# Two attention stages rewritten: row-tiled scores, 32-column value weights, split projections interleaved with the units

## The diff under test

Weights and inputs of the projections are split into an fp32r high part (ScalarE) and an fp32r low part (VectorE, or GpSimd for the weights of the first attention); each projection is three fp32r products where it was one fp32 product. A unit now holds two heads of each of two groups. Its scores use the 32 rows of each head alone, without zeroed queries; in the causal stage the mask is put first, by two matmuls a unit. VectorE normalizes the weights ahead of the flips, ScalarE copies the flipped weights out (VectorE did), and the mixes take 32 columns of the values as weights and 128 columns of the flipped weights as data, so that the context comes out transposed and the context flips go. The projections of the next image are put into the units of this one, one job a unit, in bank 7. The image loops are unrolled. The weights of the dense block that follows are loaded in pieces, since their place in memory is now used during the attention.

```diff
+            for i in range(8):
+                pool.wait_ge(att["wh"], HEAD + i + 1)
+                nc.gpsimd.tensor_tensor(att_low[2][i], att_raw[2][i], att_high[i].bitcast(F32), ALU.subtract).then_inc(att["wl"], 1)
             attention(2)
...
+            def parted(high, low):
+                return [(high[0], high[1]), (high[0], low[1]), (low[0], high[1])]
-                def maps(b, w, bank):
-                    for g in range(NG):
-                        product(PS[:, bank + g // 2, PIX * (g % 2):PIX * (g % 2) + PIX],
-                                [(w(k, g), xnt[:, k, :]) for k in range(KC)]).then_inc(s["qk"], 1)
...
+                def maps(b, w, pair, bank):
+                    for h in range(2):
+                        g = 2 * pair + h
+                        last = product(PS[:, bank, PIX * h:PIX * h + PIX], [one for k in range(KC) for one in parted(
+                            (w(0, k, g), xnt[0][:, k, :]), (w(1, k, g), xnt[1][:, k, :]))])
+                    last.then_inc(s["qk"], 1)
...
                     w = P * keys(causal_, t)
-                    for h in range(HPG):
-                        out = two_banks(n)[:, h, 0:w]
-                        last = nc.tensor.matmul(out, qz[:, g, h, P * t:P * t + P], kT[:, g, 0:w], start=True, stop=not causal_)
-                        if causal_:
-                            last = nc.tensor.matmul(out[:, P * t:P * t + P], identb[:, :], causalb[:, :], start=False, stop=True)
+                    if causal_:
+                        for r in range(2):
+                            nc.tensor.matmul(two_banks(n)[:, 2 * r:2 * r + 2, P * t:P * t + P], identb[:, :],
+                                             causalb[:, :].unsqueeze(1).to_broadcast([P, 2, P]), start=True, stop=False, skip_group_check=True)
+                    for h in range(2):
+                        for r in range(2):
+                            g, q = head(n, 2 * r + h)
+                            rows = slice(HD * q, HD * q + HD)
+                            last = nc.tensor.matmul(two_banks(n)[:, 2 * r + h, 0:w], qT[b % 2][rows, g, P * t:P * t + P],
+                                                    kT[b % 2][rows, g, 0:w], start=not causal_, stop=True, skip_group_check=causal_)
...
                     if g == 0:
-                        pe.wait_ge(s["cn"], HEAD + 2 * b + t)
+                        pe.wait_ge(s["cl"], HEAD + 2 * b + t)
                     for f in range(2):
-                        pe.wait_ge(s["pt"], HEAD + 4 * NG * b + 2 * n + f + 1)
-                        for hh in range(2):
-                            c = HD * (HPG * g + 2 * f + hh)
-                            last = product(PS[:, 6, c:c + HD], [(PT[:, f, hh, j, :], V[:, j, c:c + HD])
-                                                                for j in range(keys(causal_, t))])
+                        pe.wait_ge(s["pt"], HEAD + 2 * u + f + 1)
+                        for j in range(keys(causal_, t)):
+                            for hh in range(2):
+                                group, q = head(n, 2 * hh + f)
+                                c = HD * (HPG * group + q)
+                                last = nc.tensor.matmul(PS[HD * q:HD * q + HD, 6, P * group:P * group + P], V[b % 2][:, j, c:c + HD],
+                                                        PT[:, f, hh, j, :], start=j == 0, stop=j == keys(causal_, t) - 1,
+                                                        tile_position=(0, HD * q))
...
+                    if n == 2 and nxt:
+                        pe.wait_ge(s["xl"], HEAD + 2 * b + 4)
+                        maps(b + 1, A["q"], 0, 7)
...
+                for u in range(UNITS * b0, end):
+                    b, n = u // UNITS, u % UNITS
+                    flips(u)
+                    if u + 2 < end:
+                        scores(u + 2)
+                    job(b, n)
+                    mixes(u)
+                    job_after(b, n)
...
+                def flipped(u):
+                    w = keys(causal_, u % UNITS // NG)
+                    for f in range(2):
+                        act.wait_ge(s["t"], HEAD + 2 * u + f + 1)
+                        src = PS[:, 4 + f, :].rearrange("p (h j n) -> p h j n", h=2, j=2)
+                        nc.scalar.activation(PT[:, f, :, 0:w, :], src[:, :, 0:w, :], ACT.Copy).then_inc(s["pt"], 1)
...
+                    flipped(u)
+                    if nxt and n in (0, 1):
+                        columns(b + 1, n, 7)
+                    if u + 2 < end:
+                        exps(u + 2)
...
+                def weights(u):
+                    n = u % UNITS
+                    w = P * keys(causal_, n // NG)
+                    dve.wait_ge(s["e"], HEAD + u + 1)
+                    own(v.reciprocal(slots_of(rinv, n), slots_of(sums, n)))
+                    for h in range(HPG):
+                        g, q = head(n, h)
+                        c = HEADS * (n // NG) + HPG * g + q
+                        ins = v.tensor_scalar(PR[:, n % 2, h, 0:w], PR[:, n % 2, h, 0:w], rinv[:, c:c + 1], None, ALU.mult)
...
+                for u in range(UNITS * b0, end):
+                    b, n = u // UNITS, u % UNITS
+                    if u + 1 < end:
+                        weights(u + 1)
+                    if n == 0 and b > b0:
+                        context_low(b - 1, 1)
+                    if n == NG:
+                        context_low(b, 0)
+                    if u + 2 < end:
+                        tops(u + 2)
+                    rest(b, n)
```

More of the change, by code:

```diff
@@ L124, in build @@
         HALF = 12288
-        WC = sb("WC", [P, 8192])
+        with ExitStack() as place:
+            WC = place.enter_context(nc.sbuf_tensor("WC", [P, 8192], F32))
+        WCR = sb("WCR", [P, 8192], F32R)
         R = sb("R", [P, NT, D])
         H = sb("H", [P, NT * D])
-        SC = sb("SC", [P, 5120])
+        with ExitStack() as place:
+            SC = place.enter_context(nc.sbuf_tensor("SC", [P, 5120], F32))
+        SCR = sb("SCR", [P, 5120], F32R)
         CST = sb("CST", [P, N_CONST])
@@ L313, in two_banks, with head, slots_of @@
             return PS[:, 2 * (n % 2):2 * (n % 2) + 2, :].rearrange("p b (h n) -> p (b h) n", h=2)
+        def head(n, slot):
+            pair, rows = n % NG // 2, n % 2
+            return 2 * pair + slot % 2, 2 * rows + slot // 2
+        def slots_of(ap, n):
+            pair, rows = n % NG // 2, n % 2
+            first = HEADS * (n // NG) + 2 * HPG * pair
+            both = ap[:, first:first + 2 * HPG].rearrange("p (h r) -> p r h", h=2)
+            return both[:, 2 * rows:2 * rows + 2, :]
         hidden_ps = {l: [PS[0:w, 4 + m, 0:(to - c) * P].rearrange("p (c n) -> p c n", n=P) for m, (w, c, to) in enumerate(EXP[l]["pieces"])]
@@ L398, in slots_in @@
                              allow_slow_non_contiguous=True).then_inc(rou["slots"], 16)
+            up = a["base_gu"].rearrange("(k p) n -> k p n", p=P)
+            sp.wait_ge(att["v"], HEAD + 2 * B)
+            for k in range(KC - 1):
+                sp.dma_start(base_gu[:, k, :], up[k]).then_inc(ld_base, 16)
+            sp.wait_ge(att["y"], HEAD + 2 * B)
+            sp.dma_start(base_gu[:, KC - 1, :], up[KC - 1]).then_inc(ld_base, 16)
             store_rows(2)
+            sp.wait_ge(att["res"], HEAD + NT)
+            sp.dma_start(OB[:, :], a["fb2"].partition_broadcast(P)).then_inc(ld_rows3, 16)
+            sp.dma_start(VB[:, :], a["bo3"].partition_broadcast(P)).then_inc(ld_rows3, 16)
             slots_in(2)
-            sp.wait_ge(tok_a, NT // 2)
-            sp.wait_ge(tok_d, NT // 2)
             experts(2)
@@ L654, in attention, with weights_in, rows_flip @@
                 causal_ = A["causal"]
-                pe.wait_ge(ld_a2 if l == 2 else ld_a3, 64)
+                b0 = B * AT[l]
+                end = UNITS * (b0 + B)
                 if causal_:
                     pe.wait_ge(made, 4)
-                def rows_flip(b, t, first=False):
+                def weights_in(parts):
+                    pe.wait_ge(s["wl"], HEAD + (8 if l == 2 else 8 + parts))
+                def rows_flip(b, t, bank):
                     pe.wait_ge(s["xn"], HEAD + 2 * b + t + 1)
[L662 to L665, removed]
@@ L682, in scores, with values @@
+                def values(b, t, bank):
+                    tok = slice(P * t, P * t + P)
+                    product(PS[:, bank, :], [one for k in range(KC) for one in parted(
+                        (xnt[0][:, k, tok], A["v"](0, k)), (xnt[1][:, k, tok], A["v"](1, k)))]).then_inc(s["v"], 1)
+                def scores(u):
+                    b, n = u // UNITS, u % UNITS
+                    t = n // NG
                     if n == 0:
-                        pe.wait_ge(s["qe"], HEAD + NG * b + NG)
@@ L734, in project @@
[L734 to L761, removed]
-                    b = img + b0
-                    units(b, True)
-                    maps(b + 1, A["q"], 0)
```

(242 more changed lines are left out.)

200 lines of the change are left out of this document (71 added, 129 removed).

## The computation

```python
# first: one bias per projection, no mask
qkv = hidden_states @ Wqkv_w.T + Wqkv_b
scores = jnp.einsum('bthd,bshd->bhts', q, k) * softmax_scale
attn = jax.nn.softmax(scores, axis=-1)
ctx = jnp.einsum('bhts,bshd->bthd', attn, v).reshape(b, s, d)
return ctx @ out_w.T + out_b
# second: causal, no bias on q, k, v
scores = jnp.where(causal, jnp.einsum('bhqd,bhkd->bhqk', q, k), -jnp.inf)
w = jax.nn.softmax(scores / jnp.sqrt(HD), axis=-1)
ctx = jnp.einsum('bhqk,bhkd->bhqd', w, v).transpose(0, 2, 1, 3).reshape(b, s, d)
return ctx @ Wo + bo
```

## The kernel as it stood

| what | value |
|---|---|
| time, median of 3 | 2076.84 us |
| span of the profiled execution | 2075.0 us |
| TensorE busy / VectorE / ScalarE / GpSimd | 91% / 48% / 33% / 16% |
| chain that ended last: TensorE / VectorE / DMA | 80% / 10% / 3% |
| mean granted TensorE clock | 0.950 |
| fp32r matmuls, 512 columns (line 878) | 1944 in 401.2 us busy |
| fp32 score matmuls (line 690), both stages | 512 in 126.6 us busy |
| 25 us windows that hold score matmuls | 200 to 475 us and 1050 to 1300 us |

### Profiler output for the unedited kernel

The page is one execution under the profiler, slowest core; times in us unless marked ns, Lnnn a source line. Parts: engine busy times, 40 slices in busy tenths (PEclk is TensorE's granted clock), DMA queues, the critical chain, the costliest instruction groups (busy, mean ns, idle before and its releaser), DMA issues.

```text
span 2075.0 us, 32399 instructions
## 1 busy us (share of the span) xinstructions
PE 1890.8 (91%) x9724; PEld 1560.6 (75%) x9725; DVE 1000.1 (48%) x1641; ACT 676.9 (33%) x1437; POOL 326.2 (16%) x410
## 2 busy tenths in 40 slices
PE   8998999998998999999489999499989998999992
PEld 3897787876886888888367777388868777898971
DVE  2233554555455444555244555534355554545665
ACT  1210322233323323343122332344433233334441
POOL 0000000000040222222110110400000061434430
PEclk9999999999999999999779999699999999999995
DMA  7000000001023443535710001000050004545566
GB/s 306 0 0 0 1 0 0 0 1 41 1 92 142 153 152 106 192 147 187 261 48 1 0 0 41 1 1 0 1 208 1 0 1 124 188 145 174 198 210 228
DMA packets 75302, 173.89 MB, mean 84 GB/s; under 512 B 16192, under 2 KB 22496, under 8 KB 69600
## 3 DMA queue, kind: packets, MB, share of 16 engines
q1 hardware_dynamic: 63968, 141.45, 19.1%
q0 software_dynamic: 11264, 31.53, 4.5%
HBM read 150.87 MB, written 22.08 MB: 83 GB/s over the span
## 4 chain that ended last, share of the span: by engine, by line
PE 80%; DVE 10%; DMA 3%; issue 3%; ACT 2%; POOL 1%; DVEq 1%; SPq 1%; ACTq 0%; POOLq 0%
PE PS L577 31%; PE PS L878 16%; PE PS L898 9%; PE PS L840 8%; PE PS L581 5%; PE PS L635 5%; PE PS L690 4%; DVE R L1277 2%; DMA WC<-in_e_gu 1%; DVE SC L1408 1%; PE PS L589 1%; DVE SC L1340 1%; DVE XL L1415 1%; DVE WE L1603 1%; DVE stat L1260 1%
## 5 line engine op out<-in xcount | busy, mean ns | idle before, releaser
L878 PE MATMUL PS<-WE,XE 128*128 128x512 f32 (+1 forms) x1944 | 401.2, 364 | 8.7 <-DVE WE L1603 7.3
L878 PEld LDWEIGHTS PS<-WE,XE 128*128 128x128 f32 x1944 | 343.3, 191 | 51.0 <-issue 9.5
L577 PE MATMUL PS<-XH,GU 128*128 128x512 f32 x864 | 280.9, 394 | 12.8 <-DVE XL L1415 9.6
L581 PE MATMUL PS<-CST,SC 128*128 128x128 f32 (+1 forms) x1213 | 181.9, 287 | 81.9 <-DVE SC L1306 33.8
L581 PEld LDWEIGHTS PS<-CST,SC 128*128 128x128 f32 (+1 forms) x1213 | 150.8, 151 | 114.1 <-issue 52.6
L898 PE MATMUL PS<-WE,XE 128*128 128x512 f32 (+1 forms) x855 | 213.7, 401 | 13.3 <-DVE WE L1603 7.5
L1603 DVE TENSOR_TENSOR WE<-WC,WE 128x704 fp32r<-128x704 f32 (+2 forms) x144 | 191.6, 1371 | 65.7 <-ACT WE L1113 43.3
L840 PE MATMUL PS<-DN,HID 128*128 128x512 f32 x840 | 202.3, 390 | 3.4 <-DVE HID L1587 3.2
L577 PEld LDWEIGHTS PS<-XH,GU 128*128 128x128 f32 x864 | 164.3, 190 | 49.0 <-DVE XL L1415 9.9
L898 PEld LDWEIGHTS PS<-WE,XE 128*128 128x128 f32 (+1 forms) x855 | 157.4, 190 | 46.8 <-DVE WE L1603 8.2
L840 PEld LDWEIGHTS PS<-DN,HID 128*128 128x128 f32 x840 | 157.3, 188 | 37.5 <-DVE HID L1587 5.0
(11 more groups left out here) (201 smaller groups left out, 2269.8 us busy)
## 6 DMA issues: line engine op xcount, KB each, us to landing
WC<-in_e_gu SPq DMA_DIRECT2D x16, 2048.0 KB, 8.7
WC<-in_e_gu SPq DMA_DIRECT2D x32, 704.0 KB, 4.3
WC<-in_e_d SPq DMA_DIRECT2D x16, 1024.0 KB, 7.2
WC<-in_e_d SPq DMA_DIRECT2D x16, 512.0 KB, 4.1
WAB<-ytok SPq DMA_DIRECT2D x8, 1024.0 KB, 12.2
WAB<-in_s_w SPq DMA_DIRECT2D x1, 5632.0 KB, 16.6
WAB<-in_base_gu SPq DMA_DIRECT2D x1, 4096.0 KB, 23.0
xrows<-SC SPq DMA_DIRECT2D x16, 256.0 KB, 2.6
```

The lines of the kernel that those rows point to most:

```text
L577: last = nc.tensor.matmul(out, lhsT, rhs, start=n == 0, stop=n == len(pairs) - 1)
L581: return nc.tensor.transpose(out, src, ident if ident_ is None else ident_)
L878: last = nc.tensor.matmul(PS[:, 2 * blk + part, 0:bw], lhsT, rhs, start=k == 0 and m == 0, stop=k == KC - 1 and m == 2)
```

## Measured

The kernel now needs 5.8% less time.

The kernel takes 1957.16 us (median of 4 runs, 1956.04 to 1957.32) against 2076.57 us for the kernel before beside it: a ratio of 0.942, interval 0.9405 to 0.9434, or 119.4 us saved. The span of the profiled execution is 1955.5 us, the mean granted clock 0.951 (before 0.950).

The account below looks back on a forecast made before the run. The prediction took TensorE to bound both attentions, with the softmax chain beside it afterwards: images of about 49 and 43 us, eight about 370, plus heads of some 60, make 430 for 535. It forecast 1970 us, between 1920 and 2025.

Parts of the forecast that it names:

- TensorE bounds the stages: Both attentions: TensorE is the bound, and an image's about 65 us are nearly all TensorE work.
- Scores and mixes halve because pairs in disjoint rows or columns of TensorE's array overlap: Both attentions: paired scores and paired mixes overlap in the array, each falling from 15 to about 8 us an image.
- The other way that it named: Strongest rival: pairs do not overlap, TensorE waits in each unit, 8.7 us a unit, about 2110 us; slower had 0.06.
- Maps keep three of four passes and take 11 us an image; values and projections save 4: Projections of both attentions: query and key maps take about 11 us an image for 14, projections and values save about 4.
- The chain of exponentials, normalizing and maxima takes 5.6 us a unit: Softmax of each unit, on ScalarE and VectorE: about 5.6 us a unit, 45 us an image unmasked, some 37 masked.
- An image of the second attention takes 43 us: Second attention: TensorE and the softmax chain, side by side, give about 43 us an image.
- The heads grow by the splits, most in the second stage: Starts of both attention stages: the weight splits lengthen them, mostly in the second, to some 60 us in all.
- The sum, 430 us for 535: Both attention stages together: eight images about 370 us and heads some 60, so 430 us for 535, 105 us saved.

## Looking back

### Why the prediction was right

The forecast was 1970 us, some 105 less than before, within 1920 to 2025; measured are 1957.16 us, 119.4 less. Way and size were right, one of its mechanisms was wrong, and several terms missed; that their sum fits so well is luck. In what follows a unit is four heads of 128 queries, eight of them to an image; maps are the query and key projections, mixes the products of the softmax weights with the values, flips transposes on TensorE.

- **The main cause of the measured gain** is that TensorE, which was the bound of both attentions, has 120.6 us less work in them (521.2 to 400.6 us busy). From the first to the last projection they took 431.4 us for 544.7, which is 113 of the 119 us. The largest part that was isolated is the shape of the tiles: with 128 rows for the scores and 128 weight columns for the mixes again, in the same order and number, the two attentions took 473.6 us, 42.2 more (the kernel 1993.95 us, 36.8 more; it computes something else, and its experts had other work). The split projections are next: with fp32 products again the attentions took 456.2 us, 24.7 more (the kernel 1979.5 us, 22.3 more). With both undone the attentions took 501.4 us. The 43 us that this is still below the kernel before are fewer mask matmuls (29.7 to 13.2 us), 11 us less waiting, no context flips (some 7 us) and 9 us that stay undivided, read from traces and not tried. The 6 us outside the attentions lie nearly all ahead of the second one, where a load of biases no longer stands in the way; this too is read and not tried.
- **TensorE bounds the stages: right.** An image of about 65 us was nearly all TensorE, and the period of an image fell from 65.3 to 50.5 us (49 forecast).
- **Scores and mixes halve because pairs in disjoint rows or columns of TensorE's array overlap: this step failed.** The size held (15 us an image each became 9.1 and 8.6, for 8 forecast), the reason did not. With neighbours put on the same 32 rows the kernel took 1958.8 us, on the same 32 columns 1960.79 us, against 1957.16: nothing. One fp32 instruction on the smaller tile is itself shorter: 0.14 us for 0.24 with 32 rows, 0.07 for 0.12 with 32 columns (group time by count, the changed kernel and the one with 128 rows and columns again).
- **The other way that it named was that pairs do not overlap, at 70 us an image and 2110 us in all.** Its condition holds, its time does not, as the single instructions are shorter. The 2110 us do not follow from the forecast's own sum either: eight images of 70 us and 60 us of heads are 620 us for 535, which makes some 2160 us in all.
- **Maps keep three of four passes and take 11 us an image; values and projections save 4: too much.** Maps took about 12.6 us (24.6 us for 187 of the 192 instructions of two images), and all three together saved 4.2 us an image instead of 7.
- **The chain of exponentials, normalizing and maxima takes 5.6 us a unit: over-sized.** Its terms as given add up to 5.5. In the last image, which has no projections to hide it, the maxima come 4.78 us apart. The chain there (start, duration, what):

```profile
383.41 1.23 DVE mx L1429
...
384.87 1.95 ACT SC L1081 x8
...
387.05 1.14 DVE SC L1440 x4
388.19 1.14 DVE mx L1429
```

  Four exponentials with four reads of their sums take 1.95 us, where 4 x (0.48 + 0.21) = 2.76 had been added up: the read overlaps the next exponential. So in the first attention TensorE, and not the chain, ends most units.
- **An image of the second attention takes 43 us: this failed as well.** Two neighbouring images there begin 52.1 us apart (their first scaled columns at 1057.00 and 1109.13 us). The units of an image's first 128 queries, which need half the keys only, have less to hide behind: between the flips of the next image's input and the fp32r low part of it stand five ScalarE passes and one of VectorE, TensorE waits for them, and the projection after it runs slowly. The timeline:

```profile
1057.00 1.51 ACT L1060 ACTIVATE SC<-PS,SMA 128x128 f32<-128x128 f32 x4 [0.88 <-PE PS L614]
...
1058.54 0.63 ACT L1064 ACTIVATE XE<-SC 128x512 fp32r<-128x512 f32 x1
...
1059.20 0.69 DVE L1409 TENSOR_TENSOR XE<-SC,XE 128x512 fp32r<-128x512 f32 x1 [1.88 <-ACT XE L1064]
...
1059.95 0.51 PE L610 MATMUL PS<-WE,SCR 128*128 128x512 f32 x1 [2.42 <-DVE XE L1409]
```

  and the window after that wait (granted clock third from the end):

```profile
1059.95:1063.60 3.65, 3.65 (x10) 2.85 (x11) 0.00 (x0) 0.61 (x4) 0.00 (x0) 0.56 0.00 0
```

  The twelve matmuls of this projection took 4.61 us in the chain, for 3.0 at the full clock. Wait and slow projection are 4.0 of the 9 us that the image takes too long. TensorE is busy for 48.1 of its 52.1 us, hardly less than in an image of the first attention (49.8): the 16 mask matmuls, of which the forecast says nothing, take 3.1 us. The rest is not divided.
- **The heads grow by the splits, most in the second stage: wrong there.** Its wait ahead of the first flips shrank from 26.17 to 18.57 us, and from the last expert product to the first projection it is 26.9 us for 33.1, in spite of the splits. The forecast did not see that in the kernel before a load of biases, 10.92 us from issue to landing, stood in that wait; the changed kernel issues it ahead of the experts.
- **The sum, 430 us for 535: right after, too low before.** First to last projection the stages took 431.4 us; before it was 544.7, as windows of 25 us had been too coarse to place their ends. That and the head are why the gain was 119 and not 105. Inside the 431 us the misses cancelled. From the row maxima of one image's third unit to those of the next one's, or to the stage's end, the images took 48.4, 50.5, 50.5 and 38.8 us in the first attention and 47.1, 52.1, 51.0 and 37.6 in the second: 188 us in each attention, where four times 49 and four times 43 are 196 and 172. The last image is short, as it has no next image's projections to make. Ahead of these stand 55.4 us in both stages, for 60.

### What to carry to other kernels

Where TensorE is busy throughout, price a change by the busy time that it removes there, and measure a period of the loop in both traces: here 65.3, 50.5 and, with parts put back, 54.7, 58.7 and 63.5 us an image add up almost by themselves. For small fp32 matmuls, address only the 32 rows that are needed, and let the 32-column operand be the weights and the wide one the streamed data: these forms are shorter one by one, in any order. When a kernel is timed that computes something else, read the price in its own stage, since stages whose work depends on the data may change with it. A right total is no proof of its terms; exchanging two loops was enough to overturn the reason given for the largest one.

### What the runs showed of the hardware

- An fp32 matmul instruction with 256 streamed columns took 0.14 us on 32 rows and 0.24 us on 128; one with 128 streamed columns took 0.07 us with 32 weight columns and 0.12 us with 128. The two small forms took as long whether their neighbours were on the same tile or not. Why they are shorter stays open: the runs exclude overlap between different rows or columns of the array as the reason. With 128 weight columns, 16 weight loads took 1.98 us and left no gap, with 32 columns 0.80 us, so that the loads are the likely reason for the mixes; the loads of the scores fill the time of neither form, and no run shows their reason. The Trainium skill, page "TensorE: Matmul & The Clock Gate", section "Why this matters for your kernels", has it that a single matmul on 32 rows takes as long as one on 128 and that the gain is in tiles running side by side; in these fp32 runs one on 32 rows took 0.14 us for 0.24, whether its neighbour was on other rows or on the same, and the measurement decides.
- One fp32r matmul of a map, 256 columns wide, took 0.13 us (24 in 3.06 us), three of them 0.38 us, against 0.45 us for the fp32 form (28.5 us for 128 instructions, two to a matmul). The three products take 0.86 of the one fp32 product's time at this width.
- After 2.42 us without work TensorE's granted clock was 0.56 for the next 3.65 us, near the lower of its two levels (1.2 of 2.4 GHz); a 512-column matmul then began every 0.43 us, and every 0.23 us later in the same projection.
